# Stack transfers that wait for their own part, and an earlier split between attention passes

### Which function is being tuned?

```python
    qkv = x @ Wqkv_w.T + Wqkv_b
    qkv = qkv.reshape(B, S, 3, NUM_HEADS, HEAD_DIM)
    q, k, v = (qkv[:, :, 0], qkv[:, :, 1], qkv[:, :, 2])
    mask = jnp.triu(jnp.full((S, S), NEG, dtype=x.dtype), 1)
    context = _self_attention(q, k, v, mask)
    for _ in range(REPETITIONS - 1):
        context = _self_attention(context, k, v, mask)
    out = context.reshape(B, S, D_MODEL) @ out_w.T + out_b
```

### What does the change do?

`stack` no longer waits for the second and third part before its first transfer; before the first transfer of each part it waits for that part. The division of a pass's output is planned in slot 23 instead of 24 of its unit, and its twelve transfers go in two steps of six, in slots 24 (the first part alone) and 25 (second and third part), instead of three steps of four in slots 25 to 27.

```diff
         h = self.K.HH[n % 3]
         w = dst.shape[2]
-        if steps[0] == 0:
-            e.wait_ge(*self.mid.at(n))
-            e.wait_ge(*self.lo.at(n))
+        seen = set()
         for s in steps:
+            if order[s] not in seen:
+                seen.add(order[s])
+                e.wait_ge(*(self.hi, self.mid, self.lo)[order[s]].at(n))
             for par in halves:
                 r = pitch * par + 8 * s
                 e.dma_start(dst[r:r + 8, :, :], h[64 * par:64 * par + 64, order[s], 0:w]).then_inc(*self.stacked.inc(n))
@@
             if self.units[u][1] < self.reps - 1:
-                rows.append((s + self.OOS + 1, "rep", u))
+                rows.append((s + self.OOS, "rep", u))
@@
-            self.stack(e, n, SPLIT_Q, K.QS[self.set(c)][:, :, 256 * bb:256 * bb + 256], 64, [2 * step, 2 * step + 1])
+            self.stack(e, n, SPLIT_Q, K.QS[self.set(c)][:, :, 256 * bb:256 * bb + 256], 64, range(3 * step, 3 * step + 3))
@@
-            u = self.at(g, self.OOS + 2 + step)
-            if u is not None and self.units[u][1] < self.reps - 1:
+            u = self.at(g, self.OOS + 1 + step)
+            if step < 2 and u is not None and self.units[u][1] < self.reps - 1:
                 self.sp_split(e, self.split_of["rep", u], "rep", u, step)
```

### Where does the old version spend its time?

One profiled execution on the slowest core, in us unless ns is written; L12 is line 12 of the kernel. 1 busy time (PEld: TensorE's weight loads), 2 busy tenths in 40 slices (PEclk: granted clock), 3 DMA queues, 4 the chain that ended last, 5 costly groups with the idle time before them and its releaser, 6 DMA issues. The chain is left out here.

```text
span 4287.7 us, 91912 instructions
## 1 busy us (share of the span) xinstructions
PE 3253.4 (76%) x33230; PEld 2220.6 (52%) x33230; DVE 2780.6 (65%) x7659; ACT 2072.2 (48%) x4656; POOL 1180.7 (28%) x2276
## 2 busy tenths in 40 slices
PE   6886888895888676948888888766983479859992
PEld 2443555463555346834554555433553456658992
DVE  5884776274787485647776777566785458955563
ACT  2664666223443444525666666543661134325661
POOL 2322221011111134640101010134321431233565
PEclk9987999797998688968999999777995599979996
DMA  4423331033220431331212020142322140122332
GB/s 89 68 34 59 58 57 27 15 95 48 32 37 11 58 70 59 88 61 29 45 23 45 21 43 25 29 65 46 58 46 67 52 127 20 37 72 79 108 97 65
DMA packets 321188, 232.56 MB, mean 54 GB/s; under 512 B 45975, under 2 KB 305668, under 8 KB 320560
## 3 DMA queue, kind: packets, MB, share of 16 engines
q1 hardware_dynamic: 306948, 199.40, 23.2%
q0 software_dynamic: 12928, 26.50, 2.1%
q10 hardware_dynamic: 864, 0.79, 0.1%
HBM read 69.21 MB, written 55.63 MB: 29 GB/s over the span
## 5 line engine op out<-in xcount | busy, mean ns | idle before, releaser
L1411 ACT ACTIVATE PT<-ps 128x512 f32<-128x512 f32 (+1 forms) x1600 | 811.5, 559 | 423.7 <-PE ps L1347 331.2
L1361 DVE TENSOR_REDUCE M<-ps 128x2 f32<-128x512 f32 x1024 | 652.8, 683 | 227.6 <-PE ps L1347 200.4
L1313 PE MATMUL ps<-SKB 51*128 51x256 bf16 (+3 forms) x3584 | 419.6, 280 | 184.5 <-DMA SKB<-HH 76.9
L1358 DVE TENSOR_REDUCE M<-ps 128x3 f32<-128x384 f32 x768 | 389.7, 549 | 128.5 <-PE ps L1347 66.2
L1504 PE MATMUL ps<-PT,VA 128*9 128x256 f32 (+1 forms) x7168 | 466.6, 381 | 1.4 <-ACT PT L1411 1.2
L1451 PE MATMUL ps<-SKB 53*128 53x256 bf16 (+3 forms) x3584 | 365.9, 273 | 72.8 <-DMA SKB<-MT 46.8
L3881 ACT ACTIVATE SKB<-ps,SKB 128x128 f32<-128x128 f32 x1032 | 295.3, 370 | 250.5 <-PE ps L3799 249.8
L1347 PE MATMUL ps<-tri,idh 64*128 64x128 bf16 x5120 | 400.4, 227 | 0.0
L1313 PEld LDWEIGHTS ps<-SKB 51*128 51x128 bf16 (+1 forms) x3584 | 131.0, 96 | 459.5 <-DVE M L1361 154.6
L3945 DVE COPY SKB<-SKB 128x1028 f32 (+1 forms) x258 | 186.9, 725 | 228.5 <-PE ps L3808 197.3
L1347 PEld LDWEIGHTS ps<-tri,idh 64*128 64x128 bf16 x5120 | 282.4, 101 | 33.3
(11 more groups left out here) (501 smaller groups left out, 6236.3 us busy)
## 6 DMA issues: line engine op xcount, KB each, us to landing
SKB<-HH SPq DMA_DIRECT2D x1212, 64.0 KB
SKB<-HH SPq DMA_DIRECT2D x576, 32.0 KB
PT<-L_sorted_rows SPq DMA_DIRECT2D x258, 64.0 KB
L_sorted_results<-SKB SPq DMA_DIRECT2D x258, 64.0 KB
SKB<-in_L3f_w SPq DMA_DIRECT2D x32, 256.0 KB, 3.7
L_sorted_rows<-TV SPq DMA_DIRECT2D x2, 4032.0 KB, 29.0
SKB<-scratch SPq DMA_DIRECT2D x2, 2048.0 KB, 11.0
SKB<-in_L1f_w SPq DMA_DIRECT2D x16, 256.0 KB, 3.2
```

The lines of the kernel that those rows point to most:

```text
L1313: k = e.matmul(self.mx_bank(m + i)[:, o:o + n], K.QS[self.set(c)][64 * i:64 * i + rows, s, 256 * bb + 128 * qt:256 * bb + 128 * qt + 128], ...
L1358: k = e.tensor_reduce(K.M3[n % 2][:, hh, 0:3], mx[:, 0:384].rearrange("p (a k) -> p a k", a=3), axis=AX.X, op=ALU.max)
L1361: k = e.tensor_reduce(K.M3[n % 2][:, hh, 0:2], mx.rearrange("p (a k) -> p a k", a=2), axis=AX.X, op=ALU.max)
L1411: e.activation(K.PT[:, x % 4, n * i:n * i + n], self.st_bank(x, i)[:, 0:n], ACT.Exp, bias=0.0, scale=self.scale).then_inc(*self.exp.inc())
```

### What were the times without the change?

| what | before |
|---|---|
| median of three runs | 4292.6 us |
| profiled execution's own time | 4289.5 us |
| its span | 4287.7 us |
| mean granted TensorE clock | 0.859 of full speed |
| TensorE matmuls busy | 3253.4 us (76%) |
| VectorE busy | 2780.6 us (65%) |
| ScalarE busy | 2072.2 us (48%) |
| GpSimd busy | 1180.7 us (28%) |
| stack transfers issued by SyncE | 1212 of 64 KB, 576 of 32 KB |

### What did the forecast say?

TensorE was taken to set the pace in the three-pass self-attention; 40 + 8 - 6 = 42 us off 4292.6 gave 4250 us, 8 in 10 between 4212 and 4287 us.

### Did it help?

Change in run time: -2.9%.

The changed kernel took 4167.36 us (median of four runs, 4165.74 to 4174.96); the kernel before, on the same chip, 4292.85 us (four runs). The ratio is 0.9714, with a 95% interval of 0.9689 to 0.974: 2.9% faster, about three times the forecast gain of 42 us. The profiled execution has a span of 4164.8 us, 122.9 us less than before.

What follows compares the result with a forecast made beforehand.

Steps and rivals of the forecast that it cites:

- TensorE sets the pace there and stops for the stacks: Three-pass self-attention: VectorE's maxima wait 197.5 us for TensorE, which stood still 52.2 us in 29 stops for stacked queries.
- about 40 of the 52.2 us would come back: Three-pass self-attention hand-overs: last landing some 4 us sooner, about 40 us back, the rest lost to bank release or shift.
- a shift behind six transfers would cost 6 us: Three-pass self-attention: the maxima's shift, queued behind six transfers, may land later for TensorE's weight loads; 6 us added.
- The other side: Three-pass self-attention: first part unready, 32 shifts up to 4.1 us later, TensorE stops 2.5 us each; about 4320 us; slower 0.06.
- 8 us would come back outside the stage: Cross-attentions: maxima waited 39.1 us in 12 stops for stacks; 8 us back, as most lie at starts of stages.

### Why was the prediction wrong?

**Main cause.** The measured 123 to 125 us have two sources. In the three-pass attention the output of a unit is divided into three parts and sent by SyncE as the queries of the next pass; at this hand-over the queries now land before TensorE wants them. That stage went from 787.0 to 705.8 us, and its stops before the first score matmul from 52.2 us to none. It took both moves together: the place of the first part ahead of the shift (a small transfer of the maxima that TensorE waits for too, in the same order on SyncE), and the division one slot sooner. With each part's transfers waiting for that part alone, and neither move, the stage took 775.0 us, with the division alone moved sooner 771.1 us, with the first part alone sent ahead 770.3 us, and with both 705.8 us. Single moves gave 4 and 5 us, less than the 10 to 20 us by which executions of one kernel differ; together they gave 69 us. With the division alone sooner, the finished parts stood in SyncE's order behind the shift, and 53.2 us of stops stayed. With the first part alone ahead, six transfers of 3.9 us held the shift up by 2.2 us in the hand-over read, and TensorE stopped 69.6 us at the exponent scores. The second source is that the transfers of a part now wait for that part alone, in every stage that stacks operands: with this alone the kernel took 4234.18 us against 4289.34 us, and 38.7 us of its gain lay outside the three-pass stage, 12.0 us in it.

**That TensorE sets the pace there and stops for the stacks: right.** The prediction took the gain from 29 stops of 1.8 us, to be removed by sending the first part ahead of the shift and making all parts a slot sooner. All 52.2 us of them went.

**That about 40 of the 52.2 us would come back: mis-sized, by half.** This is one of the two steps that failed. The stage became 81.2 us shorter, though 18.9 us of new waits for the shift are already taken off in that. The step assumed that a shorter stop would be eaten by other waits, above all for banks that VectorE releases. That wait fell instead, from 37.5 to 30.4 us. And the stop cost more than its own length: the prediction left TensorE's granted clock as it was, but it had fallen after many of the stops, and came up when they went. The same matmuls of the stage took 654.7 us of TensorE's time before and 618.6 us after, at 0.92 and 0.97 of full clock. The kernel that sends the first part ahead of the shift without the sooner division shows the two costs side by side. Both rows are units with one stop for the shift, of 2.0 us in the first and 1.9 us in the second (us from and to, length; busy us of TensorE matmul, weight load, VectorE, ScalarE, GpSimd; granted clock, DMA share, GB/s):

```profile
2345.10:2360.30 15.20, 12.32 (x210) 7.65 (x208) 11.63 (x27) 10.89 (x24) 1.35 (x2) 1.00 0.12 30
2360.30:2376.80 16.50, 13.76 (x209) 8.04 (x204) 11.63 (x27) 10.88 (x24) 1.35 (x2) 0.90 0.10 26
```

Such units of the fully changed kernel, without the long stop, read:

```profile
2338.30:2352.00 13.70, 12.24 (x208) 7.59 (x206) 11.59 (x26) 10.97 (x23) 1.36 (x2) 1.00 0.13 33
2352.00:2365.70 13.70, 12.25 (x208) 7.59 (x206) 11.59 (x26) 10.97 (x23) 1.36 (x2) 1.00 0.13 33
```

A unit takes 13.7 us; with a stop of about 2 us 15.2 us; with such a stop and the fallen clock 16.5 us, as TensorE's busy time rises by 1.4 us. The Trainium skill ("TensorE: Matmul & The Clock Gate", section "HAM oscillation — how this bites in real kernels") describes this: a wait for a transfer between two stretches of matmuls can make the clock gate throttle, so that the next stretch starts at half rate, each time again. The trace agrees that the clock fell where the row reads 0.90, but the next stretch did not start slow: the first two groups of four exponent matmuls after that stop still took 0.39 us each, and only the matmuls from 2367.11 us on were slow (sixteen matmuls by the values took 1.90 us instead of 1.05 us); the stop had ended at 2365.40 us. The row that reads 1.00 shows that not every such stop brings it.

Bringing back the clock alone, without an earlier landing, gave the kernel little. With 14 extra matmuls in the stop of the kernel before, and the landing as late as before, a filled unit ran at 1.00 and took 15.1 us, but other units kept part of their stop or only had more work; the kernel gained 7 us (4282.5 against 4289.34 us). With 22 the filled units took 15.5 us, which the extra matmuls themselves filled, and no difference was left (ratio 0.9992, interval 0.9973 to 1.0011). In the changed kernel the clock came back because the stops went. Over the whole stage the gain was not divided between stop and clock, as the extra matmuls cost time of their own.

**That a shift behind six transfers would cost 6 us: right in kind, too small.** TensorE's waits for it in the stage grew from 9.2 to 28.1 us, about 0.6 us a hand-over. The other side, a loss of up to 2.5 us a hand-over, was real for the first part sent ahead without the sooner division: its stops of 69.6 us in 32 cases are 2.2 us each, and ate up what the stacks won. The sooner division is what kept the change clear of it.

**That 8 us would come back outside the stage: too small by a factor of five.** This is the other step that failed. It looked only at the cross-attentions' maxima, and counted little of their waits because most lie at starts of stages. Between the two traces 41.7 us lie outside the stage: 28.8 us before its first unit and 12.9 us behind its last. With the change of the waits alone, 24.8 us were gained before that unit and 13.9 us behind the last. In the stretch before the stage TensorE's matmuls waited less in three places: for stacks in the self-attentions (24.7 to 11.7 us), for stacks in the cross-attentions (26.5 to 14.1 us), and for the shift (35.8 to 28.7 us). The three together are 32.5 us; 7.7 of them, at the first unit of one self-attention, only lost their name, as TensorE still stood still there for 7.7 us, put down to no transfer, where it had waited 9.0 us for stacks. The starts of stages are where the time came back: the first score matmul of one cross-attention waited 8.7 us for stacks before and 3.7 us with the new waits, that of the next 5.0 us and then not at all, and the first exponent matmul of a self-attention 10.8 and 4.9 us for the shift. The short stops of the steady units between, about 1 to 2 us for stacks in the first cross-attention, stayed. Why they shrink at the starts was read from the program, not tested: SyncE works in order, so a wait for a last part holds up everything behind it.

### What carries over to other kernels?

Read an in-order queue as a list of things with deadlines: what is sent ahead must be ready early enough, and be short enough, not to make the next thing late. Moving work forward and moving its place in the queue can each be worth nothing and much together, so try them together before dropping either. Price a repeated stop of TensorE with the slower clock that can follow it: compare its busy time for the same matmuls in disturbed and undisturbed stretches. Look at starts of stages apart from the steady loop, since much of what a shortened wait gave here lay there.

### What did the runs show of the hardware that was not expected?

Two stops of nearly the same length, 2.0 and 1.9 us, were in units at a mean granted clock of 1.00 and of 0.90. Whether the clock falls after such a stop was not fixed by its length alone. In the lower case it fell late: the first groups of four matmuls after the stop still took 0.39 us, and only later ones 0.61 us. Across the unit TensorE's busy time rose from 12.32 to 13.76 us.
